# Moving one matrix product of the feed-forward branch ahead of a set of transposes on TensorE

## The edit

In the passes where `f` is at work and the pipeline isn't draining, the first half of the pointwise product is issued before the transposes of `hh` instead of behind them. The second half stays behind them. The programs of the other engines are the same.

```diff
                         te.wait_ge(v_ready.sem, v_ready.at(a, half + 1))
                         product(pk[:, half, :], wa[:, 2], half, xr, kvr_done)
+                if on(f) and not draining:
+                    pointwise(0)
                 if on(g):
 
                     te.wait_ge(h_ready.sem, h_ready.at(g))
...
                         te.wait_ge(xt1_ready.sem, xt1_ready.at(a))
                     transpose_all(hh, t4_done)
                 if on(f) and not draining:
-                    pointwise(0)
                     pointwise(1)
                 if on(g):
```

## What the kernel has to compute

```python
x = x + attn(layernorm(x))            # k, v, r products, a scan over time, output product
x = x + ffn(layernorm(x))

# ffn(x)
xc = causal_depthwise_conv(x, dw_kernel) + dw_bias           # 3 taps
xc = silu(einsum('bdl,ed->bel', xc, pw_w) + pw_b)            # the pointwise product
x1 = x + xc
logits = einsum('bsd,ed->bse', x1, router_w) + router_b      # 8 experts, top 2, softmax -> rw
ye = silu(einsum('bsd,eod->bseo', x1, expert_w) + expert_b)
moe_out = einsum('bse,bseo->bso', rw, ye) @ out_w.T + out_b
h = rmsnorm(x1 + moe_out, norm_w)
ff = gelu(h @ ff_down_w.T + ff_down_b) @ ff_up_w.T + ff_up_b
return h + ff
```

## The kernel as it stood

| what | value |
|---|---|
| time, median of 3 runs | 971.12 us (970.77 to 971.91) |
| profiled execution: its own time, its span | 976.06 us, 974.3 us |
| TensorE matmul busy | 885.0 us (91%) |
| VectorE busy | 854.7 us (88%) |
| ScalarE busy | 720.0 us (74%) |
| GpSimd busy | 212.2 us (22%) |
| mean granted TensorE clock | 0.973 |
| TensorE waits between 300 and 700 us | for `hh` of VectorE 5.7 us in 7 waits, for `ye` of ScalarE 4.1 us in 14 waits |

### Profiler output for the unedited kernel

How to read it: one execution, slowest core, us unless ns; L and a number is a source line. 1 busy time by engine, 2 the same in 40 slices (tenths; PEclk the granted TensorE clock), 3 DMA queues, 4 the chain that set the end, 5 groups by cost and what they waited for, 6 DMA issues and landing times. The chain is left out here.

```text
span 974.3 us, 15789 instructions
## 1 busy us (share of the span) xinstructions
PE 885.0 (91%) x4288; PEld 482.3 (50%) x4288; DVE 854.7 (88%) x1579; ACT 720.0 (74%) x1233; POOL 212.2 (22%) x472
## 2 busy tenths in 40 slices
PE   1566999999999999999999999999999999969895
PEld 0233555555545555554555555554555555535542
DVE  4997899999999999999999999999999998947562
ACT  3748787887878787886978787786978788545642
POOL 5360402221131302222131212113130220111000
PEclk9787999999999999999999999999999999989997
DMA  6110100101010000101010010101010000100000
GB/s 211 44 43 1 44 1 1 66 1 66 0 65 0 32 32 0 65 0 65 0 65 0 0 65 0 65 0 65 0 43 22 23 23 1 44 1 22 1 22 22
DMA packets 28772, 29.66 MB, mean 30 GB/s; under 512 B 2090, under 2 KB 28484, under 8 KB 28484
## 3 DMA queue, kind: packets, MB, share of 16 engines
q1 hardware_dynamic: 28740, 29.27, 9.0%
HBM read 20.87 MB, written 8.39 MB: 30 GB/s over the span
## 5 line engine op out<-in xcount | busy, mean ns | idle before, releaser
L1287 DVE SCALAR_TENSOR_TENSOR comb<-ye,rw,comb 128x256 f32<-128x256 f32 x448 | 216.2, 483 | 24.5 <-ACT ye L714 10.5
L714 ACT ACTIVATE ye<-pe 128x512 f32<-128x512 f32 x256 | 151.5, 596 | 104.6 <-PE pe L454 87.3
L454 PE MATMUL pe<-weh,x1l 128*128 128x512 f16 x512 | 194.0, 379 | 0.0
L453 PE MATMUL pe<-wel,x1h 128*128 128x512 f16 x512 | 194.0, 379 | 0.0
L452 PE MATMUL pe<-weh,x1h 128*128 128x512 f16 x512 | 194.0, 379 | 0.0
L450 PE MATMUL pe<-brow,ones 128*128 128x512 f16 x256 | 97.3, 380 | 8.6 <-ACT ye L714 8.6
L405 POOL TENSOR_TENSOR msv<-ms,rms_eps_c 128x2 f32<-128x2 f32 x32 | 14.5, 453 | 398.7 <-ACT sq L734 398.7
L376 POOL TENSOR_TENSOR mo<-st 128x4 f32<-128x4 f32 x32 | 12.0, 376 | 332.4 <-DVE st L1091 194.5
L454 PEld LDWEIGHTS pe<-weh,x1l 128*128 128x128 f16 x512 | 50.0, 98 | 60.5
L453 PEld LDWEIGHTS pe<-wel,x1h 128*128 128x128 f16 x512 | 50.0, 98 | 60.5
L452 PEld LDWEIGHTS pe<-weh,x1h 128*128 128x128 f16 x512 | 50.0, 98 | 50.3
(11 more groups left out here) (152 smaller groups left out, 1943.9 us busy)
## 6 DMA issues: line engine op xcount, KB each, us to landing
xa<-in_x SPq DMA_DIRECT2D x16, 512.0 KB, 3.6
xres<-in_x SPq DMA_DIRECT2D x16, 512.0 KB, 4.4
out_y<-yo SPq DMA_DIRECT2D x16, 512.0 KB, 2.9
ye<-in_w_expert SPq DMA_DIRECT2D x2, 1024.0 KB, 8.0
wa<-in_w_attn SPq DMA_DIRECT2D x1, 1024.0 KB, 11.6
wpw<-in_w_pw SPq DMA_DIRECT2D x1, 256.0 KB, 11.7
wout<-in_w_out SPq DMA_DIRECT2D x1, 256.0 KB, 7.2
wdown<-in_w_down SPq DMA_DIRECT2D x2, 64.0 KB, 5.9
```

Of the source, the lines that this page charges most:

```text
L453: nc.tensor.matmul(dst, x1h[:, h, tok], wel[:, h, cols], start=False, stop=False)
L454: mm = nc.tensor.matmul(dst, x1l[:, h, tok], weh[:, h, cols], start=False, stop=h == H - 1)
L714: act.activation(ye[:, i % NY, :], pe[:, i % 2, :], ACT.Silu, scale=1.0 / WSCALE).then_inc(ye_ready.sem, 1)
L1287: v.scalar_tensor_tensor(out=comb[:, t, :], in0=src, scalar=rw[:, t, e:e + 1], in1=comb[:, t, :], op0=ALU.mult, op1=ALU.add).then_inc(comb ...
```

## Timing with the edit

Change in run time: -0.69%.

| what | before | after |
|---|---|---|
| time, median of 10 runs each, side by side | 972.48 us (970.75 to 975.84) | 965.18 us (963.17 to 969.02) |
| ratio | | 0.9931, 95% interval 0.9916 to 0.9946 |
| profiled execution: its own time, its span | 976.06, 974.3 us | 964.94, 963.1 us |
| mean granted TensorE clock | 0.973 | 0.976 |
| one steady pass, from r product to r product | 55.45 us | 55.05 us |

A forecast was written before the change was run, and what follows sets the result against it. TensorE was taken to set the pace; 0.5 us gained at the fifth expert less 0.2 us lost at the third, in 13 passes, is about 4 us: 971.1 - 4 = 967.1 us, between 963.0 and 971.0 us.

The forecast's parts named there:

- The first half of the pointwise product starts near 424.7 us and covers the wait for hh: TensorE, ahead of the transposes of hh: about 1.7 us of work covers the 0.81 us wait, leaving TensorE about 0.8 us ahead.
- ScalarE is put back, its idle time ahead of x1h takes up most of it, and the third expert comes 0.2 us late, so that the lead is lost there: ScalarE moves back about 0.85 us, its idle 0.79 us absorbs most; third expert product 0.2 us later, losing the 0.8 us lead.
- The fifth expert's wait of about 0.5 us hangs on the router and goes: TensorE ahead of the fifth expert product: logits some 0.6 us earlier on VectorE remove a wait of nearer 0.5 us.
- The sum, 0.3 us in each of 13 passes, about 4 us: Whole kernel: 0.5 us gained less 0.2 us lost in each pass, taking 971.1 us to 967.1 us.
- TensorE sets the pace: Whole kernel: TensorE sets the pace, and it stands still 0.81 us before the transposes of hh, where the change acts.
- The other side: the logits don't come sooner, as x1l is late: Router: delayed ScalarE makes x1l late, the second wait stays, each pass gains 0.2 us: 973.7 us; chance of slower 0.10.

## Review

### Why the prediction was right, and which of its terms were off

The main cause of the gain: the change makes the router logits ready earlier. VectorE stood still for 0.73 us in each pass until TensorE had them, and TensorE later stood still for 0.52 us (0.36 us as recorded) ahead of the fifth expert, because that product takes the buffer of the third, which ScalarE reads only behind a tanh, and the tanh waits for the router gap that VectorE works out from these logits. Both waits went. This was shown without the change: with TensorE in its old order and one VectorE scan put ahead of the copy of the logits, so that the 0.73 us are filled, a pass took 54.94 us against 55.45 us before and 55.05 us with the change, and the kernel 964.76 us against 972.18 us of the kernel before, run beside it. The 0.81 us for which the transposes of hh make TensorE wait were all still there.

- *The first half of the pointwise product starts near 424.7 us and covers the wait for hh.* Held. It follows the r product without a gap (3.47 us behind its start); the down product behind the transposes comes 0.97 us earlier in the pass, so the lead was larger than the forecast 0.8 us, which was the recorded idle time; from start to start the gap was 0.97 us.
- *ScalarE is put back, its idle time ahead of x1h takes up most of it, and the third expert comes 0.2 us late, so that the lead is lost there.* Held; the term was a little too large. The transposes start 0.79 us later, the idle time shrank from 0.79 to 0.18 us, and the third expert is 0.14 us late, with a wait of 1.20 us in place of 0.23 us. With both halves of the pointwise product ahead of the transposes, which then start another 1.72 us later, a pass took 1.73 us more and the kernel 988.71 us: there is no slack left in that chain.
- *The fifth expert's wait of about 0.5 us hangs on the router and goes.* Held. The logits are copied 0.67 us earlier, the gap is there 0.72 us earlier, and the fifth expert starts 0.38 us earlier in the pass, 0.52 less 0.14 us.
- *The sum, 0.3 us in each of 13 passes, about 4 us.* Too small; this is the step that was off, in size. A steady pass is shorter by 0.40 us, 13 x 0.40 = 5.2 us; the ratio gives 6.7 us, 5.3 to 8.2 us. The twelve intervals between the r products of these passes are 4.3 us shorter in all (660.3 against 664.6 us), as those at the edges of the steady part gain less. Another 1.0 us is gained behind the last of these r products (808.86 us before, 800.19 us after). There TensorE waits for VectorE's convolution of the next sequence, 3.89 us before and 3.12 us after, and the pointwise product that needs it starts 48.39 us behind that r product before and 47.38 us after. It also starts early, at 47.28 us, in the kernel that only puts the scan ahead of the logits, and at 48.41 us, as before, in one where ScalarE only reads the third expert product ahead of the tanh. What is left of the 6.7 us, about 1.4 us, wasn't traced to a cause. The two profiled executions can't decide it: between them the fill ahead of these passes differs by 4.4 us (144.26 against 139.88 us) although TensorE's order there is the same, and over all eight kernels profiled here it ran from 137.6 to 144.3 us.
- *TensorE sets the pace.* True for the two kernels compared, but only just, and the prediction didn't weigh it: VectorE is a second limit close by. When only the fifth expert's wait was taken away in the kernel before, by letting ScalarE read the third expert product ahead of the tanh, 0.44 us were won there and 0.33 us lost at the k and r products, since VectorE had kept its 0.73 us of idle time; a pass took 55.33 us, and the kernel 968.73 us. On top of the change, the same edit gave nothing (965.38 us). And when 0.94 of the 1.20 us at the third expert were taken away as well, by a later copy of x2 on ScalarE, a pass fell by 0.13 us, to 54.92 us, and about 0.3 us of that pass is a wait of VectorE for the later copy; with 1.1 us less to do for VectorE (a sum left out) it took 54.33 us.
- *The other side: the logits don't come sooner, as x1l is late.* Met in small part, and close to more. x1l, the input of the router that ScalarE's delay moves, ends 0.14 us later in the pass (13.04 against 12.90 us). Before, TensorE reached the router 1.07 us behind it. With the change it starts the router 0.11 us behind it and 3.61 us behind the start of the output product instead of 3.45 us, in most of the 13 passes, so about 0.15 us of TensorE's lead is lost to x1l, though the trace records no wait. The logits still come in time for VectorE, which copies them without a pause. With both halves of the pointwise product ahead the router starts 4.33 us behind the output product: there TensorE does stand still ahead of the router, 0.7 us as recorded.

```profile
424.45 3.62 PE L521 MATMUL po<-wo,rwkv 128*128 128x256 f32 x16
...
426.66 1.29 DVE L1192 TENSOR_TENSOR x1l<-x,x1h 128x512 f16<-128x512 f32 x2 [0.25 <-ACT x1h L882]
...
428.06 0.17 PE L629 MATMUL pk<-brow,ones 128*128 128x8 f16 x1
```

The Trainium skill, page "Perfetto Trace Analysis", section "Identifying the Most-Contended Engine", says that the matmul busy share is not a good measure of how close a kernel is to roofline, its peak rate. No run here measures that distance. What these traces show is that the share doesn't tell the two kernels apart: 91% before and after, while the idle time moved from one wait to another and VectorE's share went from 88 to 89%.

The Trainium skill, page "Perfetto Trace Analysis", section "Optimization Strategy", advises to look for the gaps on the engine that is to be improved and for the semaphore that ends each. Here the largest gap is the wait for hh, 0.81 us a pass; covering it gained 0.40 us a pass, and the kernel that left it open was as fast.

### What to carry to other kernels

In a pipelined loop follow a covered wait to the next place where the same engine waits for another, and ask whether that other engine became later by the reordering; only what survives there is gain. Look for the wait that closes a ring over several engines (here logits, router, tanh, fifth expert) and count the idle time of the second busiest engine too: taking a wait from one engine pays only down to the limit of the next. Compare the period of a steady pass and the offsets of events within it; they repeat to about 0.1 us where whole executions differ by several us.

### What was unexpected on the hardware

The time until the first of the 13 passes varied by 6.7 us (137.6 to 144.3 us) between the profiled executions of eight kernels in which TensorE's order is the same up to there, while the steady passes of one kernel agreed within 0.12 us (55.39 to 55.51 us before, 55.04 to 55.11 us after; ten passes each). Each kernel was profiled once, so how much of this is noise and how much belongs to the kernels isn't shown; but the whole executions of the kernel before differ as much, 968.56 to 977.86 us in 21 of them. For small differences of the total, what lies outside the loop is the part to distrust.

ScalarE's table load took 1.28 us, and the next instruction followed at once, here in the kernel with the later copy of x2:

```profile
430.58 1.28 ACT L884 ACT_TABLE_LOAD   x1
431.87 0.69 ACT L890 ACTIVATE ffg<-pt,bdown 128x512 f32<-128x512 f32 x1
```

The Trainium skill, page "ScalarE: Activation LUTs", section "What ACT_TABLE_LOAD costs", gives 1283 ns for the load, which this trace bears out, and a drain of about 1380 ns beside it, of which this trace shows nothing: 0.01 us lies between the load and the next instruction. So the measurement decides.
